# Two graph layers on one core: score rows of both layers in one set of transfers, the embedding from float32r parts

## The chip, the cores and the metric
The kernel runs on one core of a Trainium2 chip. The metric is the device time of one execution in microseconds (us), the median of the runs. Five engines work side by side, each with its own queue of instructions in order: TensorE (PE, with its weight loads as PEld), VectorE (DVE), ScalarE (ACT), GpSimd (POOL) and SyncE (SP), which here only issues DMAs. They are synchronized by semaphores that are written out by hand.

## The reference
There are 32 graphs of 256 nodes with 256 features. `adj` is a 256x256 matrix of weights for each graph. All arithmetic is float32.

```python
def layer0(x, A_shape, w, a):
    s = (x @ w) @ a
    A = s[..., :, None] + s[..., None, :]
    A = jnp.tanh(A / 8.0) * 8.0
    A = jnp.where(A >= 0, A, 0.1 * A)
    A = jnp.exp(A) * A_shape
    A = A / jnp.sum(A, axis=-1, keepdims=True)
    A = A * jnp.sum(A_shape, axis=-1, keepdims=True)
    return A @ x @ w

def layer1(X, A, Wv, bv, aw, ab, Wk, bk):          # K = 3
    Xw = X @ Wv + bv
    sj, si = Xw @ aw[:d, 0], Xw @ aw[d:, 0]
    e = leaky_relu(sj[:, None, :] + si[:, :, None] + ab[0], 0.2)
    alpha = A * jnp.exp(e)
    transition = alpha / (jnp.sum(alpha, axis=-1, keepdims=True) + 1e-12)
    H, Xk = 0, X
    for k in range(3):
        H = H + Xk @ Wk[k] + bk[k]
        Xk = jnp.einsum('bij,bjd->bid', transition, Xk)
    return relu(H)

x = layernorm(x + layer0(x, adj, w, a))
x = layernorm(x + layer1(x, adj, Wv, bv, aw, ab, Wk, bk))
```

## The kernel before
One graph is the unit of work. Its 256 nodes are two tiles (T = 2) of 128 partitions, its 256 features two chunks (C = 2). The graphs pass through a software pipeline: each engine runs its own list of steps, and in each turn of its loop every step works on another graph. `steady(engine, ((step, back), ...))` writes the loop: turn u calls each step in order for graph u - back, 24 turns in all. `straight(...)` writes the steps ahead of the loop and behind it one by one, and a negative number there counts from the last graph. FIRST (line 21) is the offset at which the loops begin. These lists are orders written by hand, and an engine never leaves its order: an instruction that waits holds up all behind it on its engine. Buffers have 4 slots (SLOTS), `adj_in` and `X1` have 8 (RING).

What one graph goes through, with the TensorE groups in capitals:

- Layer 0: `next_xT` loads x transposed. EMBED (L321) is x @ w in float32 with one more column for the score s0 = x @ w @ a, so 257 columns: 4 matmuls. `s0_column` (L825, DVE) scales the score, `keep_y` (L525, ACT) copies the rest to SBUF. `send_s0` (L283) writes the column of scores to DRAM, `spread_s0` (L287) reads it back as a row into all 128 partitions. `tanh` (L475, ACT), `leaky0` (L772, DVE), `exp_0` (L489, ACT) and `times_adj0` (L612, POOL) make E0. ATTEND0 (L333) is E0 @ y in float32, its last column the sum of a row. `residual0` (L715 to L723, DVE) scales and adds x, `stats0` and `moments0` (L737, L745, DVE) give mean and variance, `std0` (L601 and L603, POOL) the inverse deviation, `shift0` (L765, DVE) the bias minus_mean, and `norm0` (L483, ACT) the normalized X1.
- Between the layers: `high` (L520, ACT) writes the high float16 part of X1, `low` (L782, DVE) the low one, and `turn` (L277, SP) transposes both with one DMA into XT.
- Layer 1: WEIGHTS2, WEIGHTS1 and WEIGHTS0 (L343) multiply XT by the three Wk, as three float16 products of high and low parts: 12 matmuls each. WEIGHTS2 also gives the two score columns of layer 1. `s1_columns` (L830, DVE), `send_s1` (L292) and `spread_s1` (L296) do for them what is done for s0. `z` (L510, ACT), `leaky1` (L777, DVE), `exp_1` (L516, ACT), `times_adj1` (L616, POOL) make E1. HOP1 (L370) is E1 @ G with G = X @ W2, `add_V1` (L751 to L757, DVE) adds V1 = X @ W1 and gives U, HOP2 (L380) is E1 @ U. `residual1` (L797), `relu_add` (L806), `stats1`, `moments1` on DVE, `std1` (POOL), `shift` (L819, DVE), `finish` (L537, ACT) and `store` end the graph.

In the loop before, TensorE's order for weights2 of graph m is: weights2 m, embed m+4, hop1 m-2, attend0 m+2, weights1 m, hop2 m-2, weights0 m. In PSUM, pY serves embed and attend0, pX serves weights2 and hop1. The order of SP is next_xT, next_rows, send_s1, next_x, next_adj, send_s0, turn, spread_s1, spread_s0.

The first four graphs of layer 0 and the first two and last three of layer 1 don't send their scores through DRAM: `diagonal_s0` and `diagonal_s1` (L837, DVE) put them on a diagonal, and `spread_s0`, `spread_s1` on TensorE (L388, L397) multiply it by ones. `stay_warm` (L426) runs 20 matmuls at the start. The constants (w, a, Wv, Wk and others) are loaded by SP and ACT at the start, and the scales of Wk's float16 parts are worked out on the chip.

The part that the change rewrites on TensorE:

```python
for t in range(T):
    for c in range(C):
        last = nc.tensor.matmul(bank[:, t, 0:D + 1], xT_in[:, g.slot, c, t:N:T], w_a[:, c, :],
                                start=(c == 0), stop=(c == C - 1))
```

## Time and profile before
| | us |
|---|---|
| median of 3 runs | 390.02 |
| lowest and highest run | 388.99, 396.89 |
| profiled execution | 387.52 |
| its span, first to last instruction | 385.7 |
| busy in the span: PE, PEld | 365.5, 317.3 |
| busy in the span: DVE, ACT, POOL | 321.7, 259.4, 151.6 |
| mean granted clock of TensorE | 0.992 of 2.4 GHz |

A record of a float32 matmul is half of one instruction of the kernel: embed has 4 matmuls a graph and 8 records. Matmuls are pipelined and their records overlap, so what a group costs is read from the starts of it and of the next group. A row of the chain or of the waits names the tile and the line; L343 is the line of all three weights groups, told apart by their tile (pX for weights2, p for the others).

### The profile page before, as it was taken

What the parts mean: (1) busy time and instruction counts of PE and PEld (TensorE: products, weight loads), DVE (VectorE), ACT (ScalarE), POOL (GpSimd) and SP (SyncE); (2) the same over time, 40 slices, a digit from 0 to 9 for tenths busy, and PEclk for the clock granted to TensorE, in tenths of its full rate; (3) what the DMA queues carried; (4) which work ended last, traced back from release to release, by engine and by line L of the source; (5) the groups of instructions that cost most, each with busy time, mean ns of one, the idle gap of its engine ahead of it and who ended that gap; (6) DMA issues with size and microseconds to landing.
All of it is one profiled execution on the core that took longest, in us unless ns stands there. A gap on an engine that the chain in (4) does not pass through costs nothing.

```text
span 385.7 us, 7707 instructions
## 1 busy us (share of the span) xinstructions
PE 365.5 (95%) x2255; PEld 317.3 (82%) x2255; DVE 321.7 (83%) x981; ACT 259.4 (67%) x581; POOL 151.6 (39%) x205
## 2 busy tenths in 40 slices
PE   8897999999989999999989999999999999999991
PEld 8676888888878888887868887888888888888881
DVE  1788789888878888878887888898888888899884
ACT  1578966787666677757766777667776677765553
POOL 1154344433344443334442344444343443352532
PEclk9989999999999999999999999999999999999998
DMA  6989468999898798979699999599999896440122
GB/s 204 387 283 163 124 136 132 186 178 162 141 186 115 193 176 183 139 172 168 109 179 165 165 174 152 133 176 182 179 154 150 184 174 128 83 57 19 35 97 109
DMA packets 74740, 60.09 MB, mean 156 GB/s; under 512 B 45408, under 2 KB 53984, under 8 KB 74720
## 3 DMA queue, kind: packets, MB, share of 16 engines
q1 hardware_dynamic: 68336, 49.49, 73.1%
q10 hardware_dynamic: 6384, 10.36, 7.6%
q8 instruction: 9, 0.15, 0.2%
q14 instruction: 11, 0.09, 0.2%
HBM read 42.99 MB, written 8.44 MB: 133 GB/s over the span
## 4 chain that ended last, share of the span: by engine, by line
PE 60%; DMA 26%; DVE 6%; issue 2%; ACT 2%; POOL 1%; SPq 1%; ACTq 1%; POOLq 0%
DMA XT<-X 17%; PE p L343 13%; PE pY L321 11%; PE pX L343 10%; PE pX L370 9%; PE pU L380 8%; PE pY L333 7%; DMA s_row<-s 4%; DMA W<-in_Wk 3%; DMA s_all<-s_row 2%; DVE X L782 2%; PE pX L333 1%; DVE X L723 1%; DVE minus_mean L765 1%; POOL rstd L603 1%
## 5 line engine op out<-in xcount | busy, mean ns | idle before, releaser
L343 PE MATMUL p<-Wh,XT 128*128 128x256 f16 x512 | 93.9, 272 | 0.0
L612 POOL TENSOR_TENSOR E<-E,adj_in 128x512 f32<-128x512 f32 x32 | 40.9, 1279 | 120.4 <-ACT E L489 120.4
L343 PE MATMUL p<-Wl,XT 128*128 128x256 f16 x256 | 69.4, 271 | 0.0
L483 ACT ACTIVATE X<-X,minus_mean,rstd 128x256 f32<-128x256 f32 x64 | 35.0, 593 | 42.6 <-DVE minus_mean L765 42.5
L370 PE MATMUL pX<-G,E 128*128 128x257 f32 x256 | 61.0, 380 | 1.4 <-ACT G L529 1.4
L380 PE MATMUL pU<-U,E 128*128 128x256 f32 x256 | 60.7, 380 | 0.0
L321 PE MATMUL pY<-w_a,xT_in 128*128 128x257 f32 x240 | 57.6, 382 | 2.4 <-DVE X L723 1.5
L601 POOL TENSOR_TENSOR var<-mv,eps 128x2 f32<-128x2 f32 x64 | 23.8, 371 | 91.5 <-DVE mv L745 91.3
L333 PE MATMUL pY<-y,E 128*128 128x257 f32 x248 | 59.1, 380 | 0.2 <-POOL E L612 0.2
L370 PEld LDWEIGHTS pX<-G,E 128*128 128x128 f32 x256 | 49.5, 195 | 7.6 <-issue 2.1
L343 PEld LDWEIGHTS p<-Wh,XT 128*128 128x128 f16 x512 | 49.5, 97 | 7.0
L333 PEld LDWEIGHTS pY<-y,E 128*128 128x128 f32 x248 | 48.1, 196 | 5.8 <-POOL E L612 0.5
L343 PE MATMUL pX<-Wh,XT 128*128 128x258 f16 x256 | 47.6, 273 | 5.5 <-DMA XT<-X 4.8
L380 PEld LDWEIGHTS pU<-U,E 128*128 128x128 f32 x256 | 47.9, 196 | 4.2
L321 PEld LDWEIGHTS pY<-w_a,xT_in 128*128 128x128 f32 x240 | 45.0, 197 | 7.5 <-issue 1.9
L603 POOL TENSOR_TENSOR rstd<-var,minus_half 128x2 f32<-128x2 f32 x64 | 45.1, 704 | 5.0
L616 POOL TENSOR_TENSOR E<-E,adj_in 128x512 f32<-128x512 f32 x32 | 40.8, 1274 | 12.3 <-ACT E L516 12.3
L537 ACT ACTIVATE res<-H,shift,rstd 128x256 f32<-128x256 f32 x64 | 34.7, 590 | 8.0 <-DVE shift L819 7.9
L765 DVE SCALAR_TENSOR_TENSOR minus_mean<-mv,rstd 128x2 f32<-128x2 f32 x32 | 35.5, 1109 | 2.7 <-POOL rstd L603 2.3
L343 PE MATMUL pX<-Wl,XT 128*128 128x258 f16 x128 | 34.9, 272 | 0.0
L343 PEld LDWEIGHTS pX<-Wh,XT 128*128 128x128 f16 x256 | 24.8, 97 | 12.0 <-DMA XT<-X 6.6
L475 ACT ACTIVATE E<-s_all,s 128x256 f32<-128x256 f32 x56 | 25.3, 501 | 13.8 <-DMA s_all<-s_row 13.8
(93 smaller groups left out, 588.6 us busy)
## 6 DMA issues: line engine op xcount, KB each, us to landing
xT_in<-in_xT SPq DMA_DIRECT2D x32, 256.0 KB, 5.7
adj_rows<-in_adj SPq DMA_DIRECT2D x32, 256.0 KB, 6.0
adj_in<-in_adjT SPq DMA_DIRECT2D x32, 256.0 KB, 6.4
x_in<-in_x SPq DMA_DIRECT2D x32, 256.0 KB, 6.1
result<-res ACTq DMA_DIRECT2D x32, 256.0 KB, 5.3
s_all<-s_row SPq DMA_DIRECT2D x55, 128.0 KB, 4.8
s_row<-s SPq DMA_DIRECT2D x55, 1.0 KB, 5.9
W<-in_Wk ACTq DMA_DIRECT2D x1, 768.0 KB, 12.9
```

Source lines behind the costliest of these rows:

```text
L321: last = nc.tensor.matmul(bank[:, t, 0:D + 1], xT_in[:, g.slot, c, t:N:T], w_a[:, c, :], start=(c == 0), stop=(c == C - 1))
L333: last = nc.tensor.matmul(bank[:, t, 0:D + 1], E0[:, g.slot, j, t:N:T], y[:, g.slot, j, :], start=(j == 0), stop=(j == T - 1))
L343: last = nc.tensor.matmul(bank[:, t, 0:hi - lo], XT[:, g.slot, xp, t, c, :], wp[:, c, lo:hi], start=(n == 0), stop=(n == 3 * C - 1))
L370: last = nc.tensor.matmul(pX[:, t, 0:D + 1], E1[:, g.slot, j, t:N:T], G[:, g.slot, j, :], start=(j == 0), stop=(j == T - 1))
L380: last = nc.tensor.matmul(pU[:, t, :], E1[:, g.slot, j, t:N:T], U[:, g.slot, j, :], start=(j == 0), stop=(j == T - 1))
L475: last = nc.scalar.activation(E0[:, g.slot, j, :], row, ACT.Tanh, bias=s0[:, g.slot, j:j + 1])
L483: last = nc.scalar.activation(X1[:, g.place, t, :], X1[:, g.place, t, :], ACT.Identity, bias=minus_mean0[:, g.slot, t:t + 1], scale=rstd0[ ...
L537: last = nc.scalar.activation(res[:, g.slot, t, :], H[:, g.slot, t, :], ACT.Identity, bias=shift1[:, g.slot, t:t + 1], scale=rstd1[:, g.sl ...
L603: nc.gpsimd.tensor_tensor(rstd[:, g.slot], var[:, g.slot], minus_half[:, :], ALU.pow)\
L612: nc.gpsimd.tensor_tensor(E0[:, g.slot], E0[:, g.slot], adj_in[:, g.place], ALU.mult).then_inc(E0_ready, 1)
L616: nc.gpsimd.tensor_tensor(E1[:, g.slot], E1[:, g.slot], adj_in[:, g.place], ALU.mult).then_inc(E1_ready, 1)
L765: nc.vector.scalar_tensor_tensor(out=minus_mean0[:, g.slot], in0=mv0[:, g.slot, :, 0], scalar=-1.0, in1=rstd0[:, g.slot], op0=ALU.mult, op ...
```

## The change
- **Scores.** One DRAM tensor `pair_row` holds the row of layer 0 of graph g beside the row of layer 1 of graph g-4, which uses the same slot. `send_pair(g)` waits for both columns and writes them with one DMA, `spread_pair(g)` reads both rows back with one DMA, the steps `tanh(g)` and `z(g-4)` use them. Graph 4 has no partner yet: `send_s0` writes its s0 to both rows. `scores` replaces `s0` and `s1`, `pair_all` replaces `s0_all` and `s1_all`.
- **Biases.** `shift0` and `shift` leave VectorE. GpSimd's `std_and_shift` does four operations of 128x2 for each layer: variance plus eps, minus the mean, the power, the product.
- **Embedding.** ScalarE copies xT and w_a to float32r (`high_xT`, `high_w`), GpSimd subtracts that from xT (`low_xT`), VectorE from w_a (`low_w`). EMBED is three float32r products, 12 matmuls of 258 columns. The parts of xT have two buffers (`half`).
- **Start.** The constants on ScalarE's queue are issued only once w has landed. `product` now lies in the space of `res`.
- **Orders.** All five lists are new. TensorE's loop is now, for weights2 of graph m: weights1 m-1, hop1 m-3, weights0 m-3, embed m+4, hop2 m-3, weights2 m, attend0 m+2. Layer 1's spread by TensorE is used for the last four graphs, before for the last three.

```diff
@@ scores, on SP
-            def send_s0(g):
-                done(sp, s0_ready, g)
-                sp.dma_start(s0_row[g.number].rearrange("(p t) -> p t", t=T), s0[:, g.slot]).then_inc(s0_sent, 16)
-            def spread_s0(g):
-                sp.wait_ge(s0_sent, (g.number + 1 - S0_SPREAD) * 16)
-                sp.dma_start(s0_all[:, g.slot], s0_row[g.number][None, :].to_broadcast([P, N]))\
-                    .then_inc(s0_landed[g.slot], 16)
...
+            def send_pair(g):
+                done(sp, s1_ready, g, -SLOTS)
+                first(sp, s0_ready, g)
+                first(sp, s1_ready, g, -SLOTS)
+                sp.dma_start(pair_row[g.number].rearrange("k (p t) -> p k t", t=T), scores[:, g.slot, 1:3])\
+                    .then_inc(pair_sent, 16)
+            def spread_pair(g):
+                sp.wait_ge(pair_sent, (g.number + 1 - S0_SPREAD) * 16)
+                sp.dma_start(pair_all[:, g.slot], pair_row[g.number][None].to_broadcast([P, 2, N]))\
+                    .then_inc(pair_landed[g.slot], 16)
...
-            steady(sp, ((next_xT, -1), (next_rows, -1), (send_s1, 4), (next_x, -1), (next_adj, 0), (send_s0, 0),
-                        (turn, 3), (spread_s1, 4), (spread_s0, 0)))
+            steady(sp, ((next_rows, 1), (spread_pair, 4), (turn, 6), (send_pair, 3), (next_xT, 0), (next_x, 2),
+                        (next_adj, 3)))
@@ TensorE
-                landed(pe, xT_landed, g)
+                done(pe, xT_low_ready, g)
                 freed(pe, g, bank_sem, ahead)
                 bank = embed_bank(g)
                 for t in range(T):
+                    n = 0
                     for c in range(C):
-                        last = nc.tensor.matmul(bank[:, t, 0:D + 1], xT_in[:, g.slot, c, t:N:T], w_a[:, c, :],
-                                                start=(c == 0), stop=(c == C - 1))
+                        for xp, wp in ((xT_high, w_high), (xT_high, w_low), (xT_low, w_high)):
+                            last = nc.tensor.matmul(bank[:, t, 0:D + 2], xp[:, g.half, c, t:N:T], wp[:, c, :],
+                                                    start=(n == 0), stop=(n == 3 * C - 1))
+                            n += 1
...
-            steady(pe, ((weights2, 4), (embed, 0), (hop1, 6), (attend0, 2), (weights1, 4), (hop2, 6), (weights0, 4)))
+            steady(pe, ((weights1, 5), (hop1, 7), (weights0, 7), (embed, 0), (hop2, 7), (weights2, 4), (attend0, 2)))
@@ ScalarE
             act.dma_start(a_all[:, :], a[None, :].to_broadcast([P, D])).then_inc(ld_a, 16)
+            act.wait_ge(ld_w, 16)
...
+            def high_w():
+                act.wait_ge(wa_ready, 1)
+                nc.scalar.activation(w_high[:, :, :], w_a[:, :, :], ACT.Copy).then_inc(w_high_ready, 1)
+            def high_xT(g):
+                landed(act, xT_landed, g)
+                done(act, embedded, g, -2)
+                nc.scalar.activation(xT_high[:, g.half], xT_in[:, g.slot], ACT.Copy).then_inc(xT_high_ready, 1)
...
-            steady(act, ((tanh, 1), (finish, 7), (exp_0, 1), (z, 5), (sum_adj, 0), (store, 7), (exp_1, 5), (norm0, 2),
-                         (keep_G, 3), (high, 2), (keep_V1, 4), (keep_y, -1)))
+            straight(((high_xT, 0), (high_w, None), (high_xT, 1), (sum_adj, 0), (high_xT, 2), (keep_y, 0),
...
+            steady(act, ((keep_V1, 6), (high_xT, 0), (keep_G, 5), (sum_adj, 2), (tanh, 2), (finish, 8), (z, 6),
+                         (norm0, 3), (exp_0, 2), (high, 3), (keep_y, 0), (exp_1, 6), (store, 8)))
@@ GpSimd
-            def inverse_std(g, mv, mv_ready, var, var_ready, rstd, rstd_ready):
+            def std_and_shift(g, mv, mv_ready, var, var_ready, rstd, rstd_ready, shift, negated, ready):
                 done(pool, mv_ready, g)
                 nc.gpsimd.tensor_tensor(var[:, g.slot], mv[:, g.slot, :, 1], eps[:, :], ALU.add).then_inc(var_ready, 1)
+                nc.gpsimd.tensor_tensor(shift[:, g.slot], zeros[:, :], mv[:, g.slot, :, 0], ALU.subtract)\
+                    .then_inc(negated, 1)
                 done(pool, var_ready, g)
                 nc.gpsimd.tensor_tensor(rstd[:, g.slot], var[:, g.slot], minus_half[:, :], ALU.pow)\
                     .then_inc(rstd_ready, 1)
+                done(pool, negated, g)
+                done(pool, rstd_ready, g)
+                nc.gpsimd.tensor_tensor(shift[:, g.slot], shift[:, g.slot], rstd[:, g.slot], ALU.mult)\
+                    .then_inc(ready, 1)
+            def low_xT(g):
+                done(pool, xT_high_ready, g)
+                nc.gpsimd.tensor_tensor(xT_low[:, g.half], xT_in[:, g.slot], xT_high[:, g.half].bitcast(F32),
+                                        ALU.subtract).then_inc(xT_low_ready, 1)
...
-            steady(pool, ((times_adj0, 2), (std0, 3), (times_adj1, 6), (std1, 7)))
+            steady(pool, ((std0, 4), (times_adj0, 3), (times_adj1, 7), (low_xT, 0), (std1, 8)))
@@ VectorE
+            def low_w():
+                dve.wait_ge(w_high_ready, 1)
+                nc.vector.tensor_tensor(w_low[:, :, :], w_a[:, :, :], w_high[:, :, :].bitcast(F32), ALU.subtract)\
+                    .then_inc(w_low_ready, 1)
...
-            steady(dve, ((leaky0, 2), (residual0, 3), (stats0, 3), (moments0, 3), (leaky1, 6), (residual1, 7),
-                         (shift0, 3), (relu_add, 7), (s1_columns, 4), (stats1, 7), (moments1, 7), (s0_column, 0),
-                         (low, 3), (keep_V0, 5), (shift, 7), (add_V1, 6)))
+            steady(dve, ((stats0, 3), (moments0, 3), (add_V1, 7), (leaky0, 2), (leaky1, 6), (s0_column, 0),
+                         (keep_V0, 7), (low, 3), (residual1, 7), (s1_columns, 4), (relu_add, 7), (stats1, 7),
+                         (moments1, 7), (residual0, 2)))
```

## Rows read from the trace of the kernel before
**Rows 1.** Windows view, the loop's stretch: busy us (instructions), clock, DMA share, GB/s
```profile
core 0: us, PE busy (x) PEld busy (x) DVE busy (x) ACT busy (x) POOL busy (x), PEclk, DMA share, GB/s
56.10:325.50 269.40, 263.55 (x1634) 229.29 (x1633) 232.57 (x696) 191.00 (x433) 110.56 (x144) 1.00 0.94 162
```
**Rows 2.** Timeline of one step: start us, length us, engine, line, operation
```profile
121.24 1.27 POOL L616 TENSOR_TENSOR E<-E,adj_in 128x512 f32<-128x512 f32 x1
121.33 1.20 DVE L765 SCALAR_TENSOR_TENSOR minus_mean<-mv,rstd 128x2 f32<-128x2 f32 x1
...
121.93 0.28 PE L343 MATMUL pX<-Wh,XT 128*128 128x258 f16 x1
...
123.26 1.91 PE L321 MATMUL pY<-w_a,xT_in 128*128 128x257 f32 x8
...
125.01 1.90 PE L370 MATMUL pX<-G,E 128*128 128x257 f32 x8
...
126.75 1.90 PE L333 MATMUL pY<-y,E 128*128 128x257 f32 x8
...
127.34 0.88 DVE L757 SCALAR_TENSOR_TENSOR U<-pX,r,V 128x256 f32<-128x256 f32 x2
...
128.48 0.27 PE L343 MATMUL p<-Wh,XT 128*128 128x256 f16 x1
...
129.79 1.90 PE L380 MATMUL pU<-U,E 128*128 128x256 f32 x8
```
**Rows 3.** The chain that ended last, pieces: start us, length us, what
```profile
56.14 1.74 PE pY L321 x8
...
67.03 1.74 PE pY L321 x8
...
126.18 7.02 DMA XT<-X
...
159.09 6.64 DMA s_row<-s
165.75 7.14 DMA s_all<-s_row
...
325.53 1.75 PE pY L321 x8
```
**Rows 4.** Waits, whole span: us in total, times, longest
```profile
PEld pX L343 <- DMA XT<-X: 6.6, 9, 2.0
```
**Rows 5.** Timeline of TensorE around a spread of scores
```profile
359.38 0.61 PE L397 MATMUL pS<-diagonal,ones 128*128 128x128 f32 x4
359.82 0.27 PE L343 MATMUL pX<-Wh,XT 128*128 128x258 f16 x1
```
**Rows 6.** Groups by line, whole span: busy us, mean ns, idle before, releaser
```profile
L612 POOL TENSOR_TENSOR E<-E,adj_in 128x512 f32<-128x512 f32 x32 | 40.9, 1279 | 120.4 <-ACT E L489 120.4
L321 PEld LDWEIGHTS pY<-w_a,xT_in 128*128 128x128 f32 x240 | 45.0, 197 | 7.5 <-issue 1.9 <-DMA xT_in<-in_xT 1.1
L765 DVE SCALAR_TENSOR_TENSOR minus_mean<-mv,rstd 128x2 f32<-128x2 f32 x32 | 35.5, 1109 | 2.7 <-POOL rstd L603 2.3
L343 PEld LDWEIGHTS pX<-Wh,XT 128*128 128x128 f16 x256 | 24.8, 97 | 12.0 <-DMA XT<-X 6.6 <-issue 1.4 <-DVE Wl L694 0.8
L601 POOL TENSOR_TENSOR var<-mv,eps 128x2 f32<-128x2 f32 x64 | 23.8, 371 | 91.5 <-DVE mv L745 91.3
L520 ACT ACTIVATE X<-X 128x512 f16<-128x512 f32 x32 | 19.8, 620 | 0.2
L819 DVE SCALAR_TENSOR_TENSOR shift<-mv,rstd 128x2 f32<-128x2 f32 x32 | 4.9, 152 | 1.2 <-POOL rstd L603 1.1
```
**Rows 7.** Timeline of the start
```profile
1.17 0.45 ACTq L452 DMA_DIRECT2D wv<-in_Wv  x1
...
4.95 1.28 ACT L525 ACT_TABLE_LOAD   x1 [4.95 <-issue]
...
5.83 0.42 DVE L634 CUSTOM_DVE_ANT_0 product<-w_a,a_all 128x256 f32<-128x256 f32 x1 [5.83 <-DMA w_a<-in_w]
...
7.28 1.98 PE L321 MATMUL pY<-w_a,xT_in 128*128 128x257 f32 x8
```

More of the change, by code:

```diff
@@ L12 @@
 F16 = mybir.dt.float16
+F32R = mybir.dt.float32r
 U32 = mybir.dt.uint32
@@ L199, in landed, with first @@
             eng.wait_ge(slot_sems[g.slot], n)
[L201 removed]
+        def first(eng, sem_, g, ahead=0):
             if isinstance(g.number, int):
[L204 removed]
+                done(eng, sem_, g, ahead)
         def freed(pe, g, sem_, ahead):
@@ L440, in _ @@
[L440 to L447 removed]
+                      (embed, 3, y_kept, -2), (spread_s0, 1, None), (attend0, 0), (spread_s0, 2, None),
@@ new lines, in _ @@
+                      (turn_top, 0, tanh0, 0), (spread_s0, 3, None), (attend0, 1), (embed, 4, h_ready, -4),
+                      (spread_top, 0, top_scaled, 0), (attend0, 2), (embed, 5), (attend0, 3), (need_W10, None),
+                      (weights1, 0, tanh0, 2), (need_W2, None), (weights2, 0, h_ready, 1), (embed, 6),
+                      (weights0, 0, tanh0, 1), (spread_s1, 0, up_ready, 0), (weights2, 1, G_kept, -1), (weights1, 1),
+                      (weights2, 2, G_kept, -1), (attend0, 4), (hop1, 0), (spread_s1, 1, z1, -1), (embed, 7),
@@ new lines, in _ @@
+                      (hop2, 0, tanh0, 3), (weights2, 3), (weights1, 2), (attend0, 5)))
+            steady(pe, ((weights1, 5), (hop1, 7), (weights0, 7), (embed, 0), (hop2, 7), (weights2, 4), (attend0, 2)))
+            straight(((weights1, -5), (weights0, -7), (hop1, -7), (weights0, -6), (attend0, -2, h_ready, -1),
+                      (weights2, -4), (weights0, -5), (hop2, -7), (hop1, -6), (weights1, -4),
+                      (attend0, -1, h_ready, -1), (hop2, -6), (weights2, -3), (spread_s1, -4, z1, -27),
+                      (weights0, -4), (hop1, -5), (weights1, -3), (spread_s1, -3, z1, -1), (weights2, -2), (hop2, -5),
+                      (hop1, -4), (weights1, -2), (spread_s1, -2, z1, -1), (weights0, -3), (weights2, -1), (hop2, -4),
+                      (hop1, -3), (spread_s1, -1, z1, -1), (weights0, -2), (hop1, -2, U_ready, -1), (hop2, -3),
+                      (weights1, -1), (hop1, -1, U_ready, -1), (hop2, -2), (weights0, -1), (hop2, -1)), B)
```

224 lines of the change are left out of this document (100 added, 124 removed).

## The prediction
> **What bounds the kernel now.** I read the page first, for the engines' shares, then the busy time of the loop's stretch: TensorE 263.6 of 269.4 us [rows 1], but its records overlap, so that share proves nothing by itself. The test is whether its groups of matmuls follow each other without a hole. The timeline of one step of the loop [rows 2] answers that: the start of each group less the start of the one before is the real price. Twelve float16 matmuls of weights2 (258 columns) take 123.26 - 121.93 = 1.33 us, the twelve of weights1 or weights0 (256 columns) 129.79 - 128.48 = 1.31. The eight records of one float32 group take 125.01 - 123.26 = 1.75 (embed) or 126.75 - 125.01 = 1.74 (hop1), and attend0 the same; hop2 has the shape of these. So a float16 matmul costs about 0.110 us and a float32 record 0.218, two passes; a float32 matmul is two records, hence four passes. One graph is 1.33 + 2 x 1.31 + 4 x 1.74 = 10.9 us of TensorE.
>
> Next the chain that ended last, for the starts of embed [rows 3]: 56.14 and 67.03 are 10.89 apart, the price just summed, so a step without a stall is bound by TensorE alone. From embed 7 (56.14) to embed 31 (325.53) lie 24 steps in 269.4 us, 11.22 each; 24 x 10.89 would be 261.4. About 8.0 us of the loop are stalls. The list of waits names them [rows 4]: weights2 waits for the transposing DMA of XT. The reader should see that turn(g) is issued only after attend0(g), residual0, stats0, moments0, std0, shift0, norm0, high and low, and that weights2 wants it less than two steps later. The chain also passes once through the two hops of a score row, 6.64 and 7.14 us [rows 3].
>
> **Embedding.** Eight records at 0.218 become 4 x 3 = 12 float32r matmuls of 258 columns. No row has float32r. Lower bound: the float16 group with the same 12 matmuls and 258 columns, 1.33 us. Upper bound: each matmul costs what a two-pass float32 record does, 12 x 0.218 = 2.62; four passes each would be 5.2. I take 1.33: it is the nearest row in columns, count and scheme (three products of parts), and a float32 pass already streams 257 columns of four bytes in 0.109 us [rows 2], so the width of an element doesn't slow a pass. The weight loads could spoil it: a float32 load lasts 197 ns, a float16 one 97 [rows 6]. But four float32 matmul records of only 128 columns, each with its own such load, fill 359.38 to 359.82 [rows 5]: 0.11 us each, so loads of 197 ns follow each other every 0.11 us and stay under 258 columns. The price per embed is 1.33 - 1.75 = -0.42.
> The six embeds ahead of the loop run where TensorE waits for others, so I count 26: 26 x 0.42 = -10.9 us.
>
> **What the parts cost elsewhere.** high_xT is one ScalarE copy of 128x512, like L520: 0.62 us; ScalarE is busy 191.0 of 269.4 us [rows 1], 7.96 a step, and goes to 8.6 of 10.5. low_xT is one GpSimd subtraction of 128x512, like L612: 1.28. Each std gains a negation and a product, bounded by the 0.37 of L601 each, so 1.5 for both layers. GpSimd goes from 110.6 / 24 = 4.6 to 7.4 a step [rows 1, 6]. VectorE loses shift0 (1.11) and shift (0.15) [rows 6]: from 232.6 / 24 = 9.7 to 8.4. All three stay below 10.5. That is also what hides these edits: without cover, high_xT and low_xT in series (1.9 us) would stop embed, but both run a step ahead.
>
> **The stalls.** attend0(m+2) now ends step m and weights2(m+2) is sixth in step m+2; before they were fourth and first. Time between them was the rest of step m (1.31 + 1.74 + 1.31), plus a step of 10.9: 15.3 us. Now it is a step of 10.5 plus weights1, hop1, weights0, embed and hop2 (7.4): 17.9. The chain to XT is also shorter, since shift0's 1.11 becomes at most two POOL operations of 0.37, and a turn took 7.02 from issue to landing [rows 3]. Longest single wait was 2.0 [rows 4], covered by 2.6 more. I keep 1.5 us of 8.0 for what is late next, the pair of score rows: -6.5 us. send_pair(g) waits for s0 of g and s1 of g-4, with next_xT, next_x and next_adj queued behind it on SP; these loads have four or eight buffers. The s0 score must wait for weights2, 3.1 us later (hop2, weights2), then two hops of 6.64 + 7.14 at worst. Between embed(m+4) and attend0(m+4) lie two steps and more, 24 us, and tanh, leaky, exp and times_adj need about 3.5, so it fits with about 3 left. s1 has the same 24 us from weights2 to hop1. SP issues two DMAs less a graph, the bytes stay. Their share of 0.94 [rows 1] times 11.22 is 10.5 us a step, no more than the new step even if all that share is needed work.
>
> **The head.** Before, embed 0 starts at 7.28, after w_a lands at 5.83 and two products [rows 7]. ScalarE issued six DMAs from 1.17 to 4.95 [rows 7], 3.8 us; now they come after w_a has landed, and high_xT 0 and high_w stand behind them. If w_a lands at 5.83, ScalarE is free at 9.6, its table load takes 1.28, then high_xT 0 (0.62), and low_xT 0 (1.28): embed 0 at 12.8. If w_a lands sooner because fewer transfers compete, or the table is loaded ahead, 10.3. I take 11.8, +4.5 us, because what follows (scores, exponentials, the weights' scales behind the load of W, itself 3 to 5 us later) is a chain of latencies and carries it on. The idle time may halve TensorE's clock for a few us. Bounds: +2, if the earlier sum_adj and spreads give some back, and +8.
> **The tail.** One more spread_s1 (0.44) and one more step of hop1, hop2 and weights0 after the last embed: +1.
>
> Sum: -10.9 - 6.5 + 4.5 + 1.4 = -11.5. From the profiled span 385.7 this gives 374.2; the profiled execution took 387.52, 1.8 more than its span, so 376.0 us. The runs' median before is 390.02, 2.5 above the profiled execution, so against it the change is -3.6%. About 2% (7.8 us) is what a measurement of this kernel can tell from no change: faster means below 382.2, slower above 397.8.
>
> **The rivals.**
> 1. *float32r isn't one pass* (the other side). Speaks for it: no row has the type, and its elements are four bytes as float32's. At 2.62 us a group: 26 x 1.29 = +33.5, or 410 us; with weight loads in series, 12 x 0.197 = 2.36, 403 us. It undoes the gain from 1.77 us a group (147 ns a matmul) and is clearly slower from 2.17 (180 ns). Chance 0.10.
> 2. *GpSimd and VectorE get in each other's way.* minus_mean (L765) takes 1109 ns and the like operation L819 152 [rows 6]; one L765 starts at 121.33, just behind POOL's product of 1.27 us at 121.24, and ends with it [rows 2]. If GpSimd's third big operation holds one of low, relu_add, leaky0, leaky1 or r0 each step, the delay reaches U. Between hop1 and hop2 there were 129.79 - 126.75 = 3.04 us, and U was ready at 127.34 + 0.88 = 128.22 [rows 2], 1.57 to spare; now weights0 and embed leave 2.64, so 1.17 to spare. Against it: one hold is 1.28 at most and usually partial. At 0.35 us a step it costs 8 us: 384. Chance 0.13.
> The Trainium skill (SBUF — State Buffer, SBUF: two separate sides) calls the shared port pair an exclusive lock between a GpSimd operation and a VectorE one with two SBUF inputs; 1109 against 152 ns agrees. By it the three big products and the five such VectorE operations, 3.8 and 2.9 us of every step, can't overlap: 6.7 of 10.5, which still fits and only moves delays.
> 3. *The DMA stalls stay*, as transposes still share the queues and the pair adds a wait on SP ahead of the loads: +6.5, 382.5. Chance 0.12.
> 4. *The head or the tail cost the upper bound*: +4 to +8, 380 to 384. Chance 0.10.
> My forecast has 0.55.
>
> **How the numbers follow.** The forecast's own range is 371 (no stalls, head +2) to 380. Cases 2 to 4 add up to 388 with two of them together. The range 370 to 388 leaves out rival 1 and a little. Faster: 0.55 and about half of rivals 2 to 4, with the half above 382.2 for same: 0.75. Same 0.15, slower 0.10.
>
> **What would show it.** Embed groups 1.33 us apart from their successor, with PE records of about 273 ns; embed starts 10.5 apart; no PE wait on XT; VectorE's busy time down by 40 us and ScalarE's up by 20; first embed near 11.8. Wrong would be: PE waits on U or E that end at POOL or VectorE, groups longer than 1.77, or a first weights group later than 40 us.

## The result, and the profile after

| | before | after |
|---|---|---|
| median of 4 runs, us | 389.82 | 383.72 |
| lowest and highest run | 388.99, 396.89 | 383.15, 385.37 |
| span of the profiled execution | 385.7 | 381.6 |
| mean granted clock | 0.992 | 0.979 |

Some executions of a kernel come out slower as a whole (396.89 is one), and the ratios leave them out. The ratio is 0.986 (95% interval 0.982 to 0.990): 1.4% faster, where 3.6% was forecast. The direction and the wide range (370 to 388) held. The size did not: 383.72 lies outside the forecast's own range (371 to 380), and by the threshold that the prediction set itself (faster means below 382.2) it is "same", which had a chance of 0.15. The profiled span should have been 374.2 and was 381.6; 7.4 us have to be found. The profiled execution of the kernel before (387.52) was 1.5 us faster than the fastest of its runs in the table, so spans show a gain of 4.1 us where the medians show 6.1.

The first part of the page after, busy time of each engine:

```profile
PE 359.4 (94%) x2387; PEld 317.8 (83%) x2387; DVE 316.9 (83%) x921; ACT 274.0 (72%) x614; POOL 224.7 (59%) x366
```

ScalarE rose by 14.6 us and GpSimd by 73. VectorE fell by 4.8 only, where 40 were expected: it gave up the biases and was then held up elsewhere (below).

The windows view after: the first embeds, a stretch of the start, the loop from embed 7 to embed 31 (the stretch of [rows 1]), and the tail.

```profile
13.85:20.00 6.15, 6.15 (x38) 6.15 (x39) 3.40 (x11) 2.52 (x6) 3.10 (x3) 0.72 1.07 394
36.00:44.00 8.00, 5.70 (x20) 4.55 (x21) 5.54 (x15) 6.08 (x11) 4.42 (x8) 0.63 0.96 243
...
58.40:316.60 258.20, 256.97 (x1745) 227.22 (x1744) 228.73 (x656) 203.75 (x461) 168.13 (x267) 1.00 0.63 171
316.60:373.50 56.90, 56.90 (x376) 50.12 (x375) 49.25 (x145) 33.76 (x71) 26.92 (x48) 1.00 0.27 74
```

In this stretch TensorE is idle for 1.2 us, before for 5.9 (269.4 - 263.5). The first of its 24 steps, 58.40 to 72.29, is 13.9 us long: it still belongs in part to the order of the start, with one weights group more, and holds the idle 1.2 us. The DMA share went from 0.94 to 0.63 although the loop now moves 171 GB/s and before 162. The granted clock is 0.72 and 0.63 in the two early stretches and 1.00 behind them.

The chain that ended last, after, for the starts of embed (compare [rows 3]):

```profile
72.29 1.47 PE pY L328 x12
...
114.78 1.47 PE pY L328 x12
...
284.73 1.47 PE pY L328 x12
```

From 72.29 to 114.78 lie four steps of 10.62 us, and from 114.78 to 284.73 sixteen of 10.62. Every step costs the same: no stall is left. But the step was to be 10.5 and embed's group 1.33; it is 1.47. The timeline of one embed shows the matmuls one by one (start, length):

```profile
125.49 0.29 PE L328 MATMUL pY<-w_high,xT_low 128*128 128x258 f32 x1
125.61 0.28 PE L328 MATMUL pY<-w_high,xT_high 128*128 128x258 f32 x1
125.73 0.28 PE L328 MATMUL pY<-w_low,xT_high 128*128 128x258 f32 x1
...
126.70 1.89 PE L388 MATMUL pU<-U,E 128*128 128x256 f32 x8
```

They start 0.12 us apart. A float16 matmul of 258 columns starts 0.11 behind the last [rows 2].

The list of waits after (total, times, longest), which was 6.6 us, 9 times, before [rows 4], and then the line of the transposes on issue to landing, before and after:

```profile
PEld pX L351 <- DMA XT<-X: 0.7, 1, 0.7
```

```profile
DMA to landing us min/median/max: 2.7/6.3/8.6
```

```profile
DMA to landing us min/median/max: 3.0/3.1/5.8
```

Last the start, from TensorE's timeline (in brackets the idle time ahead and what ended it). Before, embed 0 started at 7.28 [rows 7] and the first weights group at 33.24.

```profile
13.85 0.37 PE L328 MATMUL pY<-w_high,xT_high 128*128 128x258 f32 x1 [4.96 <-DVE w_low L682]
...
15.21 0.42 PE L328 MATMUL pY<-w_low,xT_high 128*128 128x258 f32 x1
15.42 0.42 PE L328 MATMUL pY<-w_high,xT_low 128*128 128x258 f32 x1
...
33.03 2.01 PE L341 MATMUL pY<-y,E 128*128 128x257 f32 x8 [1.92 <-POOL E L648]
...
37.10 0.36 PE L328 MATMUL pY<-w_high,xT_high 128*128 128x258 f32 x1 [2.06 <-DVE X L763]
...
40.46 3.77 PE L341 MATMUL pY<-y,E 128*128 128x257 f32 x8 [1.20 <-ACT y L543]
```

The first weights group follows at 44.02. After the idle 4.96 us the float32r matmuls start 0.215 us apart instead of 0.12, and attend0 at 40.46 takes 3.77 instead of 1.9: these are stretches at 1.2 GHz, half the full clock (the granted clock from 40 to 44 us is 0.50). The kernel before has such a stretch too, but a shorter one. The windows from embed 0 to embed 7, before and after:

```profile
7.28:56.14 48.86, 44.38 (x261) 37.34 (x261) 38.71 (x124) 33.27 (x82) 17.78 (x20) 0.97 0.81 227
```

```profile
13.85:58.40 44.55, 37.91 (x231) 32.95 (x231) 34.17 (x105) 30.59 (x71) 23.96 (x31) 0.89 0.53 160
```

**A budget of the span.** Each span is split here into 32 times the loop's period, TensorE's price of 32 graphs, and the rest, which holds start, tail and stalls. All numbers are from the chains and pages of these runs; the experiments are explained below.

| | period | x 32 | rest | span |
|---|---|---|---|---|
| before | 10.89 | 348.5 | 37.2 | 385.7 |
| forecast | 10.47 | 335.0 | 39.2 | 374.2 |
| after | 10.62 | 339.8 | 41.8 | 381.6 |
| e1, float32 embedding | 10.90 | 348.8 | 36.5 | 385.3 |
| e3, constants at once | 10.62 | 339.8 | 36.1 | 375.9 |
| e5, before with turn ahead | 10.89 | 348.5 | 30.4 | 378.9 |
| e8, e3 with float16 parts | 10.49 | 335.7 | 36.9 | 372.6 |

The miss is 4.8 us of period (32 x 0.15) and 2.6 us of rest. In the rest, before held 8.0 us of loop stalls; after holds none and is still 4.6 larger, so start and tail grew by some 12.6 us where the forecast had 8.5 (39.2 less the 1.5 kept for stalls, against 37.2 less 8.0).

### The profile page after: what moved, and what is told of

Read it like the earlier page. It is cut to its first block, busy times and chain, and to the rows that moved or that the text cites. A ratio compares the mean times of both kernels' runs of the same rounds, so it can differ in the third digit from the quotient of the medians.

```text
span 381.6 us, 8099 instructions
## 1 busy us (share of the span) xinstructions
PE 359.4 (94%) x2387; PEld 317.8 (83%) x2387; DVE 316.9 (83%) x921; ACT 274.0 (72%) x614; POOL 224.7 (59%) x366
## 4 chain that ended last, share of the span: by engine, by line
PE 85%; DMA 4%; ACT 3%; DVE 2%; POOL 2%; issue 2%; ACTq 1%; POOLq 0%; SPq 0%
PE p L351 21%; PE pX L378 14%; PE pU L388 14%; PE pY L341 14%; PE pX L351 10%; PE pY L328 10%; DMA w_a<-in_w 1%; DMA pair_all<-pair_row 1%; DMA pair_row<-scores 1%; POOL xT_low L642 1%; POOL E L648 1%; PE pS L405 1%; ACT res L555 1%; ACTq L468 0%; DVE X L763 0%
## 5 line engine op out<-in xcount | busy, mean ns | idle before, releaser
L648 POOL TENSOR_TENSOR E<-E,adj_in 128x512 f32<-128x512 f32 x32 | 40.8, 1276 | 53.8 <-ACT E L498 53.8
L341 PE MATMUL pY<-y,E 128*128 128x257 f32 x248 | 61.4, 391 | 5.0 <-POOL E L648 3.8
L652 POOL TENSOR_TENSOR E<-E,adj_in 128x512 f32<-128x512 f32 x32 | 45.4, 1418 | 24.9 <-ACT E L525 24.9
L642 POOL TENSOR_TENSOR xT_low<-xT_in,xT_high 128x512 fp32r<-128x512 f32 x32 | 49.5, 1548 | 16.8 <-ACT xT_high L539 16.8
L555 ACT ACTIVATE res<-H,shift,rstd 128x256 f32<-128x256 f32 x64 | 34.8, 592 | 33.3 <-POOL shift L629 33.1
L341 PEld LDWEIGHTS pY<-y,E 128*128 128x128 f32 x248 | 47.1, 200 | 10.6 <-POOL E L648 4.3
L378 PEld LDWEIGHTS pX<-G,E 128*128 128x128 f32 x256 | 47.9, 196 | 4.9 <-POOL E L652 0.4
L492 ACT ACTIVATE X<-X,shift,rstd 128x256 f32<-128x256 f32 x64 | 34.9, 594 | 22.3 <-POOL shift L629 22.2
L815 DVE SCALAR_TENSOR_TENSOR X<-X 128x512 f16<-128x512 f32 x32 | 37.7, 1177 | 12.1 <-ACT X L529 12.1
L328 PE MATMUL pY<-w_high,xT_high 128*128 128x258 f32 x120 | 37.5, 312 | 7.0 <-DVE w_low L682 5.0
L621 POOL TENSOR_TENSOR var<-mv,eps 128x2 f32<-128x2 f32 x64 | 15.3, 239 | 47.4 <-DVE mv L785 47.1
L328 PE MATMUL pY<-w_high,xT_low 128*128 128x258 f32 x120 | 35.0, 292 | 0.0
L328 PE MATMUL pY<-w_low,xT_high 128*128 128x258 f32 x120 | 34.5, 287 | 0.0
```

What stands on the lines that cost most here:

```text
L328: last = nc.tensor.matmul(bank[:, t, 0:D + 2], xp[:, g.half, c, t:N:T], wp[:, c, :], start=(n == 0), stop=(n == 3 * C - 1))
L341: last = nc.tensor.matmul(bank[:, t, 0:D + 1], E0[:, g.slot, j, t:N:T], y[:, g.slot, j, :], start=(j == 0), stop=(j == T - 1))
L378: last = nc.tensor.matmul(pX[:, t, 0:D + 1], E1[:, g.slot, j, t:N:T], G[:, g.slot, j, :], start=(j == 0), stop=(j == T - 1))
L492: last = nc.scalar.activation(X1[:, g.place, t, :], X1[:, g.place, t, :], ACT.Identity, bias=shift0[:, g.slot, t:t + 1], scale=rstd0[:, g. ...
L555: last = nc.scalar.activation(res[:, g.slot, t, :], H[:, g.slot, t, :], ACT.Identity, bias=shift1[:, g.slot, t:t + 1], scale=rstd1[:, g.sl ...
L642: nc.gpsimd.tensor_tensor(xT_low[:, g.half], xT_in[:, g.slot], xT_high[:, g.half].bitcast(F32), ALU.subtract).then_inc(xT_low_ready, 1)
```

## The experiments

e1 to e4 shared one chip, e5, e6, e8 and e9 a second, e7 and e10 to e12 a third. The kernel before was slower on each of them than in the result (389.0 to 390.0): its runs that enter the ratios took 391.7 and 396.0 us on the first chip, 398.0 to 402.9 on the second, 393.7 to 397.8 on the third. The runs of a kernel without stalls in its loop lie 0.6 to 4.3 us apart, most of them under 2. So a ratio to before says as much about the chip as about the edit, and versions are compared by their times and spans. The changed kernel itself did not run on these chips. e6 differs from it by an edit that leaves its loop as it is, and took 383.75 us on the second chip against 383.72; so its time is taken to carry over, but differences of one or two microseconds between chips are not measured gains.

**e1: the embedding alone undone.** EMBED is again four float32 matmuls, `high_xT`, `low_xT`, `high_w` and `low_w` are gone, all else is as after.

```diff
-                done(pe, xT_low_ready, g)
+                landed(pe, xT_landed, g)
...
-                        for xp, wp in ((xT_high, w_high), (xT_high, w_low), (xT_low, w_high)):
-                            last = nc.tensor.matmul(bank[:, t, 0:D + 2], xp[:, g.half, c, t:N:T], wp[:, c, :],
-                                                    start=(n == 0), stop=(n == 3 * C - 1))
+                        last = nc.tensor.matmul(bank[:, t, 0:D + 1], xT_in[:, g.slot, c, t:N:T], w_a[:, c, 0:D + 1],
+                                                start=(c == 0), stop=(c == C - 1))
```

> The changed kernel with the embedding back in four float32 matmuls of 257 columns straight from xT and w_a, so without high_xT, low_xT, high_w and low_w; orders, pair of score rows and biases on GpSimd stay, and so does the late issue of the constants. Theory A (the new orders took the 8 us of stalls out of the loop, and the parts of the embedding save 24 x 0.28 = 7 us there but lose about as much at the start, where embed 0 waits for high_xT, high_w and low_w): a loop period of 10.90 us without stalls, embed 0 near 7.5 us instead of 13.85, the first weights group near 37 instead of 44, span about 380, so about 381 us, 2 to 3 less than the changed kernel. Theory B (the gain over the kernel before comes from the cheaper embedding, the start costs the same either way): 26 x 0.28 = 7 us more than the changed kernel, about 391.

387.19 us (386.98 to 387.58), 3.5 above the changed kernel. The period is 10.90, again without stalls: the parts save 0.28 a step, 9.0 us of 32 graphs, and cost 5.3 of rest. So the stalls are gone without the parts. And the late start of embed is not the whole of the head: here embed 0 starts at 7.14, the rest (36.5) is still 7.3 us above that of the kernel before without its stalls (29.2), and the gap only moves to embed 3:

```profile
7.14 1.91 PE L326 MATMUL pY<-w_a,xT_in 128*128 128x257 f32 x8
...
17.68 3.66 PE L326 MATMUL pX<-w_a,xT_in 128*128 128x257 f32 x8 [3.00 <-ACT y L540]
```

**e7: the stride.** The constants at once (as e3, below), and the stationary columns contiguous instead of every second one. Which tile a node falls in changes with it, so the outputs are those of mixed rows.

```diff
-                            last = nc.tensor.matmul(bank[:, t, 0:D + 2], xp[:, g.half, c, t:N:T], wp[:, c, :],
+                            last = nc.tensor.matmul(bank[:, t, 0:D + 2], xp[:, g.half, c, t * P:(t + 1) * P], wp[:, c, :],
```

> The changed kernel with the constants at once, its stationary operand read as 128 neighbouring columns (t*128 to t*128+127) instead of every second one, so the nodes come out in another order: this part of the result is another than the reference's. If float32r's 0.121 us a matmul is its stride of 8 bytes between columns: groups of 1.33 us, span near 372.5. If it is the type alone: groups stay at 1.47, span near 375.9.

One run, 377.25 us, span 375.5 against 375.9 of e3. The matmuls still start 0.12 us apart, and the step takes 10.60 us instead of 10.62. Of the 0.15 that a step missed the forecast by, the stride makes 0.02.

```profile
109.43 0.28 PE L328 MATMUL pY<-w_high,xT_low 128*128 128x258 f32 x1
109.55 0.28 PE L328 MATMUL pY<-w_high,xT_high 128*128 128x258 f32 x1
```

**e8: the type.** e3 with the parts in float16.

```diff
-        w_high = sb("w_high", [P, C, D + 2], F32R)
+        w_high = sb("w_high", [P, C, D + 2], F16)
-        w_low = sb("w_low", [P, C, D + 2], F32R)
+        w_low = sb("w_low", [P, C, D + 2], F16)
...
-        xT_high = sb("xT_high", [P, 2, C, N], F32R)
-        xT_low = sb("xT_low", [P, 2, C, N], F32R)
+        xT_high = sb("xT_high", [P, 2, C, N], F16)
+        xT_low = sb("xT_low", [P, 2, C, N], F16)
```

> The changed kernel with the constants issued at once and the parts of xT and w_a in float16 instead of float32r; same twelve matmuls of 258 columns, same strided stationary operand. If the 0.121 us a matmul of float32r comes from its type (four-byte operands, its weight load): groups of 1.33 us, period 10.48, 24 to 26 times 0.14 = 3.5 us less than the same kernel with float32r (375.9 us span): 372.5 span, 374 to 375 us. If it comes from the stride of 2 of the stationary operand: groups stay at 1.47 and the time at 377 to 379.

374.48 us (373.62 to 375.76), ratio to before 0.935 (0.925 to 0.945); against the 389.82 of the result it would be 0.961. Matmuls of one source line, with all their weight loads, after and in e8 (duration in ns, smallest, median, largest):

```profile
L328 PEld LDWEIGHTS pY<-w_low,xT_high x92: 196/198/198, 72.1 to 306.9; 128*128 128x128 f32 x92
L328 PE MATMUL pY<-w_low,xT_high x92: 281/282/283, 72.3 to 307.0; 128*128 128x258 f32 x92
```

```profile
L328 PEld LDWEIGHTS pY<-w_low,xT_high x92: 97/98/99, 76.8 to 308.6; 128*128 128x128 f16 x92
L328 PE MATMUL pY<-w_low,xT_high x92: 271/272/273, 76.9 to 308.7; 128*128 128x258 f16 x92
```

The float16 matmuls start 0.11 us apart, and the step falls to 10.49 us. With e7 this settles the first term: nearly all of the 10% is the price of the float32r type. Whether its stream or its weight load of twice the length sets them, no run separates.

**e3: the start.** Only the wait ahead of ScalarE's six constants is taken out.

```diff
             act.dma_start(a_all[:, :], a[None, :].to_broadcast([P, D])).then_inc(ld_a, 16)
-            act.wait_ge(ld_w, 16)
```

> The changed kernel with ScalarE's constants issued at once, without the wait for w. Theory A: w lands at 5.8 in both kernels, so ScalarE is free 4 to 5 us sooner (at 5 instead of 9.9), embed 0 starts near 9.5 instead of 13.85, and W lands 4 us sooner: 379 to 380 us. Theory D (the wait protects the loads of w and xT, which would land later among the constants): embed 0 no sooner than 12, 383 us or more.

378.69 us (377.66 to 379.4): 5.0 below the changed kernel, 5.7 by the spans. `w_a` lands near 5.8 in both, so the delay of the other constants brought it nothing, and embed 0 starts at 9.69. The changed kernel's ScalarE at the start:

```profile
5.82 0.40 ACTq L461 DMA_DIRECT2D wv<-in_Wv  x1
...
8.26 1.63 ACTq L468 DMA_DIRECT2D bk_all<-in_bk  x1
9.92 1.28 ACT L539 ACT_TABLE_LOAD   x1 [9.92 <-issue]
11.21 0.63 ACT L539 ACTIVATE xT_high<-xT_in 128x512 fp32r<-128x512 f32 x1
```

While it issues DMAs, from 5.82 to 9.89, ScalarE computes nothing, and `high_xT`, `high_w`, `low_w` and embed 0 queue behind.

**e2 and e9: float32 for the first four embeds**, so that the start doesn't wait for the parts; e2 with the constants late as in the changed kernel, e9 with them at once.

```diff
+PLAIN = 4
...
+                if isinstance(g.number, int) and g.number < PLAIN:
+                    landed(pe, xT_landed, g)
...
+                    return
```

> The changed kernel with the first four graphs embedded in float32 straight from xT, all others in float32r parts; high_w and low_w move behind exp_0 and leaky0 of graph 0. Theory A (the start lost the rest of the gain, because embed 0 waited for ScalarE's DMA issues, its table load, two copies and VectorE's subtraction): embed 0 near 7.5 us, the first weights group near 37 to 39, loop period 10.62 as in the changed kernel, about 377 to 378 us. Theory C (the start is set by the load of W and the scales of the weights, which the late issue of the constants delays, not by embed 0): first weights group still at 42 to 44, about 382 to 384 us.

> Both changes of the start together: the first four graphs embedded in float32 and the constants issued at once. With the late constants, embed 3 waited 4.6 us for keep_y 1, which waits for the score column that stands behind products_sj, which waits for ab. Theory A2 (embed 0's delay counts once the constants are early): embed 0 at 7.3 instead of 9.7, first weights group 2 us sooner than with the constants at once alone, span 374, 376 us. Theory C2 (the start hangs on the chains of attend0, exponentials and scales that don't begin with embed 0): span 375 to 377, 378 to 379 us, no gain over the constants alone.

e2 took 383.73 us (382.54 to 386.6), no gain. Embed 0 starts at 7.85, but embed 3 has to wait 4.62 for `keep_y` 1, that for a column of scores, and that stands on VectorE behind the scores' vector of layer 1, which waits for the last small constant:

```profile
DVE res L704 <- DMA ab_all<-in_ab: 6.2, 1, 6.2
...
PE pX L331 <- ACT y L559: 4.6, 1, 4.6
```

e9 took 377.15 us (376.41 to 377.96), 1.5 below e3, its first weights group at 36.83. So the late constants hold the start by two ways, ScalarE's queue and `ab_all`, and freeing embed alone opens only the first. The parts' own latency at the start is worth about 1 us: the runs of e3 and e9 just meet (377.66 and 377.96), and the same edit on top of e8 gives 0.8 (e10).

**e4: the biases alone**, on the kernel before: `std_and_shift` on GpSimd, `shift0` and `shift` gone from VectorE.

```diff
-                         (shift0, 3), (relu_add, 7), (s1_columns, 4), (stats1, 7), (moments1, 7), (s0_column, 0),
-                         (low, 3), (keep_V0, 5), (shift, 7), (add_V1, 6)))
+                         (relu_add, 7), (s1_columns, 4), (stats1, 7), (moments1, 7), (s0_column, 0),
+                         (low, 3), (keep_V0, 5), (add_V1, 6)))
```

> The kernel before with its two biases worked out by GpSimd (one negation and one product of 128x2 more per layer), all orders otherwise as they were. Theory A (the loop's 8 us of stalls come from the chain attend0 to XT being longer than the orders leave room for): the chain loses VectorE's 1.2 us and gains a product of 0.2 to 0.4, so 0.8 us shorter, stalls fall from 8 to 2 to 4 us, 384 to 386 us. Theory E (the stalls come from the transposing DMA's contention with loads, whatever the chain): 389 to 391 us. GpSimd's products then hold VectorE's operations instead, at most 1.3 us a step.

402.17 us (399.56 to 409.04), ratio 1.019 (1.001 to 1.037). VectorE's busy time fell to 287.6 us, 34 less. The waits for XT grew (6.6 before) and the landing is no faster:

```profile
PE pX L345 <- DMA XT<-X: 15.6, 10, 4.1
PEld pX L345 <- DMA XT<-X: 13.7, 10, 3.8
```

```profile
DMA to landing us min/median/max: 3.0/6.5/10.9
```

The kernel before took 391.7 and 396.0 us on this chip and its row of 6.6 us comes from another, so part of the growth may be the chip's. The edit brought no gain, but it doesn't test what a shorter chain is worth, because the chain did not get shorter. In the timelines of graphs 8 to 27 the transpose is issued 10.6 us behind the start of attend0 before and 11.3 behind it here (means). `norm0` does start sooner behind the power, 0.9 us instead of 1.3. But `low`, which ends the chain, stands behind other steps in VectorE's order: in 18 of these 20 graphs it starts with no gap behind the instruction ahead of it. The same pair without stalls, e5 and e11 below, has 10.2 us in both.

**e5: the transposes' place on SP alone**, on the kernel before. `turn` is issued ahead of the two 256 KB loads of its step (`next_x`, `next_adj`) instead of right behind them.

```diff
-            steady(sp, ((next_xT, -1), (next_rows, -1), (send_s1, 4), (next_x, -1), (next_adj, 0), (send_s0, 0),
-                        (turn, 3), (spread_s1, 4), (spread_s0, 0)))
+            steady(sp, ((next_xT, -1), (next_rows, -1), (send_s1, 4), (send_s0, 0), (turn, 3), (next_x, -1),
+                        (next_adj, 0), (spread_s1, 4), (spread_s0, 0)))
```

> The kernel before with one move in SP's loop: send_s0 and turn stand ahead of next_x and next_adj, so the two loads of 256 KB are issued behind the transposing DMA, not just ahead of it. The transpose landed in 6.3 us in the kernel before and in 3.1 in the changed one. Theory F (it is slowed by the loads in flight when it begins, so the place of turn on SP matters): landing falls to 3 to 5 us, the stalls of the loop from 8 to under 3 us, 383 to 386 us on a chip where the kernel before takes 390. Theory G (the room between attend0 and weights2 in TensorE's order is what counts; loads behind the turn slow it as well as loads ahead of it): landing stays at 6 to 7, no change beyond 1%.

381.35 us (380.38 to 382.29), ratio 0.952 (0.942 to 0.963). One moved step removes every wait of TensorE for XT and is as fast as the whole changed kernel (e6, on the same chip, took 383.75). Against the 389.82 of the result 381.35 would be a ratio of 0.978: 0.952 holds for a chip on which the kernel before is slower. The windows 80 to 300 us, before and in e5:

```profile
80.00:300.00 220.00, 214.15 (x1323) 185.80 (x1322) 189.17 (x565) 155.84 (x353) 89.26 (x116) 1.00 0.95 164
```

```profile
80.00:300.00 220.00, 220.00 (x1371) 193.79 (x1370) 195.36 (x586) 159.67 (x366) 93.44 (x122) 1.00 0.68 168
```

TensorE is never idle, and the DMA share falls from 0.95 to 0.68 while slightly more is moved. SP's timeline before, in e5 and after shows the place (start and length of the issue):

```profile
124.67 0.37 SPq L242 DMA_DIRECT2D x_in<-in_x  x1
125.15 0.37 SPq L248 DMA_DIRECT2D adj_in<-in_adjT  x1
...
126.18 1.26 SPq L277 DMA_TRANSPOSE XT<-X  x1
```

```profile
125.26 1.26 SPq L277 DMA_TRANSPOSE XT<-X  x1
126.63 0.51 SPq L242 DMA_DIRECT2D x_in<-in_x  x1
```

```profile
154.56 0.38 SPq L259 DMA_DIRECT2D adj_rows<-in_adj  x1
156.27 0.33 SPq L301 DMA_DIRECT2D pair_all<-pair_row  x1
161.56 1.24 SPq L282 DMA_TRANSPOSE XT<-X  x1
```

Before, a transpose is issued 1.5 and 1.0 us behind two loads of 256 KB. In the changed kernel the last of four such loads is 7.0 us old, and the spread of the scores 5.3. The median landing is 6.3 us before, 4.5 in e5 and 3.1 after. The place in SP's queue costs the transpose no time before its issue: before and in e5 the transpose is issued 0.1 us behind the end of `low`.

**Where the room goes.** The way from attend0 to weights2 of one graph, split by the timelines into three parts (means over graphs 8 to 27, us):

| | attend0's start to issue of the transpose | issue to landing | landing to weights2 | sum |
|---|---|---|---|---|
| before | 10.62 | 6.73 | 0.32 | 17.67 |
| e5, turn ahead | 10.21 | 4.23 | 2.44 | 16.88 |
| e11, turn ahead and biases | 10.21 | 4.21 | 2.45 | 16.88 |
| after | 10.59 | 3.47 | 5.65 | 19.71 |
| e12, after with turn behind the loads | 13.86 | 6.91 | 0.35 | 21.12 |

The stalls are in the sums of before and e12. Without them TensorE's order before leaves 16.9 us, and 10.6 + 6.7 = 17.3 was needed. The changed order leaves 19.7, 2.8 more, as the prediction had it (2.6). So, as an estimate from these rows, either half would have done: with the old landing the new order still has 19.7 - 17.3 = 2.4 us to spare, and with the old order the shorter landing has 2.4 (e5, measured).

**e11: e4 and e5 together.**

> The kernel before with the turn ahead of the loads and with both biases on GpSimd: the biases' own price once the stalls on XT are gone. If GpSimd's biases only ever touched the chain to XT: span as with the turn ahead alone, 378.9, 381 to 382 us. If they slow something else (GpSimd's four small operations holding VectorE), TensorE waits on U or E and it is over 384.

379.13 us (378.32 to 379.9), span 378.1 against 378.9 of e5. With the transposes in a good place the biases on GpSimd cost nothing and, as e5 and e11 ran on different chips, gain nothing that is measured. The waits for XT are what e4 has and e11 has not.

**e6: the scores' rows apart again.** The changed kernel, but each row of the pair has its own DMA, both ways.

```diff
-                sp.dma_start(pair_row[g.number].rearrange("k (p t) -> p k t", t=T), scores[:, g.slot, 1:3])\
-                    .then_inc(pair_sent, 16)
+                for k in range(2):
+                    sp.dma_start(pair_row[g.number, k].rearrange("(p t) -> p t", t=T), scores[:, g.slot, 1 + k])\
+                        .then_inc(pair_sent, 16)
```

> The changed kernel with the score rows of the two layers in two transfers each way again, at the same places of SP's order. Theory G (the single set of transfers gives nothing by itself, orders and room do): the loop period stays 10.62, the transpose lands in about 3.1 us, time within 1% of the changed kernel. Theory H (the merged transfers freed the DMA engines, whose share fell from 0.95 to 0.63): share back at 0.8 or more, transpose landing at 5 to 6 us, stalls of 0.1 to 0.3 us a step, 386 to 391 us.

383.75 us (383.07 to 387.36), span 381.9 against 381.6. The period is 10.62 still, the landing 3.5, the DMA share 0.67 in place of 0.63. The merged set of transfers gives nothing by itself in this kernel.

**e12: the transposes behind the loads**, in the changed kernel.

```diff
-            steady(sp, ((next_rows, 1), (spread_pair, 4), (turn, 6), (send_pair, 3), (next_xT, 0), (next_x, 2),
-                        (next_adj, 3)))
+            steady(sp, ((next_rows, 1), (spread_pair, 4), (send_pair, 3), (next_xT, 0), (next_x, 2),
+                        (next_adj, 3), (turn, 6)))
```

> The changed kernel with turn moved to the end of SP's loop, behind next_xT, next_x and next_adj: the undoing of the other half. Room in TensorE's order for XT is 17.9 us as in the changed kernel. Theory G (room suffices): the transpose lands in 5 to 7 us instead of 3.1, no wait of TensorE on XT, 383 to 385 us. Theory F (the place of turn on SP is what took the stalls away): landing 5 to 8 us and waits on XT of some tenths a step, 388 us or more.

405.94 us (405.31 to 406.81), 22 above the changed kernel, with the same room in TensorE's order. The kernel before took up to 397.8 on this chip. The median landing is 6.8 us, and the waits for XT are the largest of all:

```profile
PEld pX L351 <- DMA XT<-X: 28.8, 24, 8.0
```

A piece of the chain that ended last shows a second effect:

```profile
175.37 1.41 PE pX L351 x12
176.80 0.23 DVE scores L857
177.19 0.41 SPq L296
...
179.19 7.39 DMA XT<-X
186.63 1.51 PE pX L351 x12
```

`send_pair` waits for the score column of weights2, and `turn`, which the next weights2 wants, is queued behind it: a circle through SP. The table above splits the two: the transpose is issued 3.3 us later (3.85 us behind the end of `low`) and lands in 3.4 us more. The 5.7 us to spare would have covered either alone, as an estimate, and not the 6.7 of both. So by this estimate the room that I had counted is enough for the slow landing, but not for what `turn` waits for on SP as well.

**e10: the best version.** The changed kernel with constants at once, float16 parts, float32 for the first four embeds (e3, e8 and e9 together).

> The best of the parts together: float16 parts, the first four graphs in float32, the constants at once. The four float32 graphs alone gave 375.9 - 374.6 = 1.3 us of span over the constants at once, the float16 parts 3.3. If they add up, because one acts on the start and one on the loop: span 371.3, 373 us. If the start hangs on the other chains: as float16 alone, 372.6 and 374.5.

373.71 us (373.19 to 374.37), ratio to before 0.943 (0.934 to 0.953), span 371.4: 2.6% under the changed kernel, and 0.959 of the 389.82 of the result.

## Why the prediction was right or wrong

Two terms of the sum were mis-sized, the price of the float32r group and, most of all, the head. In the prediction's own terms the 7.4 us of span are: embedding 26 x 0.15 = 3.9 short, head and tail 11.0 instead of 5.9, so 5.1 more (worked out under the other rivals), stalls 1.5 better, together 7.5. The wide range held because it had room for two rivals at once, not because the working was right. Nearest to what came is the prediction's fourth rival, the head or tail at its upper bound (380 to 384), which had a chance of 0.10.

**The bound.** Right. A step without a stall is the sum of TensorE's groups, after as before, and the period moved with the embed group's price alone (10.89, 10.62, 10.49).

**Embedding, "I take 1.33".** The mechanism was right, the size off: float32r is one pass, its group costs 1.47 (12 x 0.12), so a step saves 0.27 us and not 0.42. On 32 graphs that is the 4.8 us of the budget. The argument that the width of an element slows no pass was drawn from float32 records and did not carry over; e7 and e8 show the type as the cause of nearly all of it. The observation that weight loads of 197 ns can follow each other every 0.11 us was made at 128 columns.

**The stalls, "-6.5 us".** The loop's stalls did go, from the second step on all of them (8.0 before). Of the three steps of the argument one held, one failed and one was missing. The room held: "Now it is [...] 17.9" against 15.3 is 2.6 more, the timelines show 2.8, and by the estimate above that alone would have been enough on the mean. No run keeps the new order of TensorE with the old landing and no circle on SP, so this stays an estimate. What failed is "The chain to XT is also shorter": from attend0 to the issue of the transpose it is 10.6 us before and after. Between the mean and variance and the start of `norm0` lie 2.7 us before and 1.7 after, but `low` takes 1.3 us on the mean instead of 0.7, as GpSimd holds it (below), and the mean and variance come 0.6 us later. On the kernel before, VectorE's order takes the gain back (e4). What was missing is the transfer: the prediction took the 7.02 us of a transpose as given, without asking what is issued just ahead of it on SP, and it fell from 6.7 to 3.5 us (means). e5 shows that this alone takes the stalls away. So the term came out right with two causes, of which the prediction knew one.

**The head, "+4.5 us".** Undersized. Embed 0 came at 13.85 instead of 11.8. `high_w` and `low_w` stand ahead of it too, and `low_w` took 1.35 us beside GpSimd's `low_xT`. TensorE's idle time up to the loop went from 11.8 us (7.28 + 48.86 - 44.38, the window from embed 0 to embed 7 before) to 20.5 (13.85 + 44.55 - 37.91 after), 8.7 more. The granted clock of these two windows is 0.97 and 0.89, so the half clock costs some 1.5 and 4.9 us (an estimate, the missing share of the clock times the window), 3.4 more. Both together are 12.1 of the 12.6 us by which start and tail grew. I had named the first weights group later than 40 us as the sign of a wrong head; it came at 44.02. The largest part that a run singles out is the late constants, 5.0 us (e3), which reach the start through `ab_all` as well as through ScalarE (e2); the prediction followed only the second path, and of the constants themselves it named W's later load without a price of its own. It priced the move at what embed 0 loses, not at what each constant's reader loses. With the constants at once and the first four embeds in float32 (e9) the rest is still 34.8 us (374.6 - 339.8) against 29.2; what of the new orders of the start makes this stays open.

**The tail.** Not tested apart. TensorE had 0.8 us of idle time between embed 31 and its last matmul before (52.37 - 51.54) and none after; the extra spread is one row of 0.45, and from TensorE's last matmul to the end it takes 7.8 us before and 8.1 after. By these rows the tail cost about nothing, where the sum has +1.4. The "one more step of hop1, hop2 and weights0 after the last embed" is work that was done ahead of it before, not more work.

**Biases and the rival of GpSimd and VectorE.** The engines do hold each other, as the rival said: after, `low` takes 679/1344/1433 ns (before 661/682/1606, smallest, median, largest), `low_xT` 1264/1718/1752 where 1280 was forecast.

```profile
L815 DVE SCALAR_TENSOR_TENSOR X<-X x32: 679/1344/1433, 35.1 to 347.3; 128x512 f16<-128x512 f32 x32
```

```profile
L642 POOL TENSOR_TENSOR xT_low<-xT_in,xT_high x32: 1264/1718/1752, 11.9 to 311.6; 128x512 fp32r<-128x512 f32 x32
```

This is why VectorE's busy time fell by 4.8 us and not by 40: without `low_xT` (e1) it is 290.8, with it 316.9. The Trainium skill (SBUF — State Buffer, SBUF: two separate sides) describes the shared port pair as an exclusive lock between a GpSimd operation and a VectorE one with two SBUF inputs, and these durations agree with it. But none of it reached TensorE: the period after is the sum of the groups, and what it added to the chain to XT the room covered. The rival's price was 0 in the loop and its mechanism real.

**The other rivals.** That the DMA stalls stay did not happen. The upper bound of the head was passed: start and tail grew by 12.6 us, less 1.6 for the six early embeds that my sum didn't count (6 x 0.27), which makes 11.0 against 5.9 forecast and 9.4 with the head at its bound of +8.

**The per cent.** The sum is -11.5 us, 2.9% of 390.02. The 3.6% comes from setting the forecast of a profiled execution (376.0) against the median of the runs, which lay 2.5 us above the profiled execution before; that 0.6% is no effect of the change. The same mix is in rival 1: its 1.77 us counts from 378.5 us and its 2.17 from 376.0.

**What to carry to other kernels.** Before the order of the bound engine is rewritten, look in the DMA queue at what is issued just ahead of the transfer that it waits for: here one moved step gave as much as the whole change. Removing an operation from a chain shortens it only if the steps behind it don't wait for their place in their engine's order. A move of loads at the start is priced by the readers of each load, not by the first matmul alone. A price for a type that the trace doesn't hold needs a margin: 10% on one group was half of the miss.

## What the runs showed of the hardware that I had not expected

- A transposing DMA landed in 3.1 us (median of 32) where the last load of an input was 7 us old, in 4.5 where loads came right behind it (e5), and in 6.3 to 6.8 where two or three were issued less than 2 us ahead (before, e12).
- The DMA share of busy time is no measure of need: 0.95 before and 0.63 to 0.69 after, in e5, e6 and e11, for 164 to 175 GB/s. So a share near 1 did not mean that the bytes needed the time.
- A float32r matmul of 258 columns costs 0.12 us, 10% more than float16's 0.11; its weight load is recorded with 198 ns as float32's, float16's with 98.
- ScalarE's six DMA issues at the start took 4.1 us in which it computed nothing, one of them 1.63.
